# Layer-norm moments taken out of the first two projection steps of a hybrid attention and feed-forward kernel

## The chip, the cores and the metric

One core of one Trainium2 chip runs the whole program. The metric is the device time of one execution in microseconds (us). The engines are PE (TensorE, matrix products), DVE (VectorE), ACT (ScalarE), POOL (GpSimd) and SP (SyncE, which issues the DMAs in the loop).

## The reference

For each of 8 batches of x, 1024 tokens by 256 channels, four layers are added to x in turn, each on the layer norm of x:

```python
x = x + attn_a(_layernorm(x))   # one shared 16-wide query/key for all 16 heads (PRIV = 0), causal, V and O
x = x + ffn(_layernorm(x))      # fp4 block quantisation of inputs, weights and the hidden row, 256 -> 704 -> 256
x = x + attn_b(_layernorm(x))   # latent attention, 16 heads, content 16 + rope 32, causal
x = x + ffn(_layernorm(x))      # the same feed-forward again

def _layernorm(x, axis=-1, eps=1e-05):
    m = jnp.mean(x, axis=axis, keepdims=True)
    v = jnp.var(x, axis=axis, keepdims=True)
    return (x - m) / jnp.sqrt(v + eps)
```

## The kernel before, in words

The heads of attn_b are done in four groups of four. The program is a row of phases with a barrier between them. In the loop (`Fori`, three turns of eight phases) a phase is one **stretch**: `attend(g)` for head group g = 0 to 3 of the running batch as the main line, and beside it the side tasks of `tasks(n, old, new)`:

- First stretch (n = 0): `out_b` (output product of the batch before), `project(1)` (queries and keys of head group 1), then the back feed-forward `ff(XV, all 8 tiles)` of the batch before.
- Second stretch (n = 1): `project(2)`, then the first attention `att_a` of the next batch. SP stores the finished batch, copies XU to XV and loads the next batch into XU at the start of it.
- Third stretch (n = 2): `project(3)`, then `ff(XU, tiles 0 to 2)`. Fourth (n = 3): the rest of that feed-forward, `latents`, `project(0)`.

First-stretch phases with a back feed-forward occur seven times in the program (batches 0 to 6), and second-stretch phases with a first attention seven times too. The eighth of each kind is without.

`attend` has steps M (a block of scores for a row maximum, group 0 only), N (the maxima transposed into QX), E (scores, then exp on ACT), X (like M, for the next group, from E number 32 on) and O. M and X are a PE product into one of 5 or 3 PSUM banks and one `tensor_reduce` on DVE (L1500).

Every step of the main line and of the side tasks is a generator that yields a nominal time. `side_by_side` always takes the step with the lowest time, so the order of each engine's instructions is fixed when the program is built, and at run time each engine goes strictly through its own list. A side task has a start t0 and a length; `run_phase` multiplies all side lengths of a phase by one `stretch`, so that they fill the main line's nominal length.

Layer norm is `moments` on DVE (8 `bn_stats`, 8 `bn_aggr`, then a chain of 13 dependent 128x8 instructions ending in L1415, each waiting for the one before) and `normalise` on ACT (8 activations into XN, L1242). `project` gives each engine four rounds: PE products, two DVE multiplies with COS and SIN (L1676, L1678), a POOL add (L715), an ACT copy (L1367), a POOL subtract (L719), an ACT copy of the content part (L1372) and a DVE subtract (L1685). In the kernel before, `project` is handed `rows` in the first three stretches and then runs moments and normalise beside these rounds: of XV in the first, of XU for att_a in the second (after the load, by `wait_ge(loaded, 16)`), of XU for the feed-forward in the third.

## Time and profile before

| | |
|---|---|
| Median of 3 runs | 4359.75 us (4347.19 to 4368.43) |
| Profiled execution | 4358.71 us, its span 4357.0 us |
| PE, DVE, ACT, POOL busy | 76%, 64%, 35%, 40% |
| Mean granted TensorE clock | 0.883 of 2.4 GHz |
| The seven first stretches with a feed-forward | 172.7 to 179.4 us each |
| Six second stretches of the loop | 115.5 to 116.4 us each |

Stretches are told from one another by the DMA of QX (L566), the first thing that SP issues in each. "First stretch" below means the one from 1257 us, "second stretch" the one from 1433 us.

### The profile page before, as it was taken

How to read it: one execution, taken by the hardware profiler on the slowest of the kernel's cores; microseconds unless marked ns; L12 is line 12 of the kernel's file. 1: busy time of each engine (PE TensorE's matmuls, PEld its weight loads, DVE VectorE, ACT ScalarE, POOL GpSimd, SP SyncE). 2: the span in 40 equal slices, each digit the busy share in tenths (PEclk: the TensorE clock that was granted, in tenths of full speed). 3: DMA queues.
4: the chain of work that ended last, by engine and by line, in shares of the span. 5: the costliest groups of instructions: out<-in, count | busy, mean ns of one | idle time of the engine just before them, and what ended most of it. 6: DMA issues, size and time to landing. Idle time of an engine off the chain costs nothing.

```text
span 4357.0 us, 59090 instructions
## 1 busy us (share of the span) xinstructions
PE 3308.4 (76%) x21180; PEld 1758.7 (40%) x21180; DVE 2780.0 (64%) x6518; ACT 1538.3 (35%) x3108; POOL 1735.6 (40%) x2542
## 2 busy tenths in 40 slices
PE   5558877878778787688777877787877778778876
PEld 3323443444434344354343444344444443434324
DVE  6844584856759466585657757486584856759437
ACT  2214333333333433233333334333333333333342
POOL 2621152633526244361444515354152633526216
PEclk7768988989989898899988989889998989989987
DMA  2022101121020210302102111112101121020200
GB/s 61 1 61 66 31 10 37 35 66 37 3 67 4 66 37 3 71 3 64 37 11 63 44 25 37 37 35 66 32 8 37 35 66 37 3 67 5 74 21 10
DMA packets 96893, 160.47 MB, mean 37 GB/s; under 512 B 13904, under 2 KB 33232, under 8 KB 95568
## 3 DMA queue, kind: packets, MB, share of 16 engines
q1 hardware_dynamic: 94704, 155.76, 14.2%
q8 instruction: 171, 2.80, 0.3%
q14 instruction: 130, 1.06, 0.1%
q10 hardware_dynamic: 1888, 0.84, 0.1%
HBM read 81.05 MB, written 58.72 MB: 32 GB/s over the span
## 4 chain that ended last, share of the span: by engine, by line
PE 30%; DVE 24%; POOL 18%; issue 13%; DMA 7%; ACT 5%; SPq 1%; POOLq 1%; DVEq 0%; ACTq 0%; another core or an unknown queue 0%
DVE NM L1500 6%; POOL HQ L765 6%; POOL SC L759 3%; PE PS L1015 3%; PE PS L956 3%; DMA BIG<-content_parts_d 3%; PE PS L823 3%; PE PS L1088 2%; PE PS L858 2%; PE PS L1152 2%; PE PS L859 2%; POOL SC L715 2%; PE PS L887 2%; PE PS L841 1%; PE PS L1149 1%
## 5 line engine op out<-in xcount | busy, mean ns | idle before, releaser
L1228 ACT ACTIVATE BIG<-PS 128x512 f32<-128x512 f32 (+3 forms) x1536 | 711.6, 489 | 1110.2 <-PE PS L859 1106.2
L1500 DVE TENSOR_REDUCE NM<-PS 128x1 f32<-128x512 f32 (+3 forms) x1536 | 800.2, 547 | 205.1 <-PE PS L844 165.8
L841 PE MATMUL PS<-BIG 128*128 128x512 f16 (+3 forms) x1536 | 484.8, 348 | 250.3 <-DVE NM L1500 164.4
L858 PE MATMUL PS<-BIG 128*128 128x512 f16 (+3 forms) x1536 | 519.4, 345 | 135.6 <-ACT BIG L1228 50.4
L1015 PE MATMUL PS<-WGU_hi,SC 128*128 128x352 f16 x2048 | 488.9, 329 | 70.7 <-DVE SC L1616 48.3
L859 PE MATMUL PS<-QX,KX 128*128 128x512 f16 (+3 forms) x1536 | 515.2, 342 | 0.0
L687 POOL TENSOR_SCALAR_AFFINE_SELECT BIG<-BIG 128x512 f32<-128x512 f32 x256 | 175.6, 686 | 789.7 <-ACT BIG L1228 788.8
L715 POOL TENSOR_TENSOR SC<-SC 128x512 f32<-128x512 f32 x128 | 161.8, 1264 | 818.9 <-DVE SC L1678 818.9
L759 POOL TENSOR_TENSOR SC<-SC 128x352 f16<-128x352 f32 x256 | 238.2, 931 | 379.7 <-DVE SC L1444 379.2
L823 PE MATMUL PS<-BIG,VB 128*32 128x512 f32 (+3 forms) x3072 | 349.6, 529 | 42.7 <-POOL BIG L687 42.7
L841 PEld LDWEIGHTS PS<-BIG 128*128 128x128 f16 x1536 | 148.5, 100 | 486.7 <-DVE NM L1500 340.1
L1325 ACT ACTIVATE SC<-PS 128x768 f16<-128x768 f16 x256 | 207.3, 810 | 330.1 <-PE PS L1070 329.8
L858 PEld LDWEIGHTS PS<-BIG 128*128 128x128 f16 x1536 | 153.5, 100 | 409.1 <-ACT BIG L1228 159.9
L1015 PEld LDWEIGHTS PS<-WGU_hi,SC 128*128 128x128 f16 x2048 | 196.6, 102 | 232.7 <-issue 72.0
L1088 PE MATMUL PS<-WD_hi,SC 128*128 128x256 f16 x1536 | 257.2, 290 | 30.9 <-ACT SC L1325 30.0
L1015 PE MATMUL PS<-WGU_lo,SC 128*128 128x352 f16 x1024 | 251.7, 329 | 0.0
L844 PE MATMUL PS<-TRI,IDB 128*128 128x128 bf16 x1024 | 231.4, 229 | 0.0
L1319 ACT ACTIVATE SC<-PS 128x352 f32<-128x352 f32 x256 | 118.4, 462 | 275.7 <-PE PS L1015 269.9
L765 POOL TENSOR_TENSOR HQ<-SC,BMH 128x352 f16<-128x352 f16 x256 | 208.8, 815 | 0.0
L765 POOL TENSOR_TENSOR HQ<-SC,BMHT 128x352 f16<-128x352 f16 x256 | 199.8, 780 | 20.1
L1088 PEld LDWEIGHTS PS<-WD_hi,SC 128*128 128x128 f16 x1536 | 152.0, 104 | 100.9 <-ACT SC L1325 58.1
L1444 DVE TENSOR_TENSOR SC<-SC 128x352 f32<-128x352 f32 (+1 forms) x320 | 179.4, 561 | 8.6
(215 smaller groups left out, 6056.7 us busy)
## 6 DMA issues: line engine op xcount, KB each, us to landing
BIG<-rope_parts_d SPq DMA_DIRECT2D x192, 256.0 KB, 4.0
rope_parts_d<-SC SPq DMA_DIRECT2D x128, 256.0 KB, 2.4
BIG<-content_parts_d SPq DMA_DIRECT2D x128, 128.0 KB, 5.6
XU<-n_L_attn_a_hidden_states SPq DMA_DIRECT2D x8, 1024.0 KB, 6.4
content_parts_d<-SC SPq DMA_DIRECT2D x64, 128.0 KB, 2.4
XV<-XU SPq DMA_DIRECT2D x8, 1024.0 KB, 4.6
out_y<-XV SPq DMA_DIRECT2D x8, 1024.0 KB, 4.6
content_parts_d<-CLQ SPq DMA_DIRECT2D x32, 128.0 KB, 2.6
```

The lines of the kernel that those rows point to most:

```text
L715: po.tensor_tensor(RT[:, 2 * (n % 2), :], RT[:, 2 * (n % 2), :], RT[:, 2 * (n % 2) + 1, :], ALU.add).then_inc(rope_ready, 1)
L759: po.tensor_tensor(HV, H1, H2, ALU.subtract).then_inc(h_rounded, 1)
L765: po.tensor_tensor(blocks(HQ[:, i % 2, j, 0:HH]), blocks(HV), spread(scale, HH // BLK), ALU.mult).then_inc(hq_parts, 1)
L823: last = mm(PS[32 * s:32 * s + 32, 3 + c, q0 - 512 * c:512], VB[:, g % 2, kt, s, :], PT[:, n % 2, s, 0:q1 - q0], start=(kt == 0), stop=(kt ...
L841: last = mm(o[:, 0:w], q[:, s, qt * P:(qt + 1) * P], kk[:, s, k0:k1], start=True, stop=not diagonal)
L844: last = mm(o[:, w - P:w], IDB[:, :], TRI[:, :], start=False, stop=True)
L858: mm(o[:, 0:q1 - q0], kk[:, s, kt * P:(kt + 1) * P], q[:, s, q0:q1], start=True, stop=False)
L859: mm(o[:, 0:q1 - q0], KX[:, s, kt * P:(kt + 1) * P], QX[:, q0:q1], start=False, stop=True).then_inc(e_psum, 1)
L1015: last = mm(o[:, 0:HH], XQP[:, xh, at:at + P], WGU[wh][:, k, n0:n0 + HH], start=(n_mm == 0), stop=(n_mm == 5))
L1088: last = mm(o[:, 0:C], HQT[:, half, hh * 384 + j * P:hh * 384 + (j + 1) * P], WD[wh][:, 3 * half + j, :], start=(n_mm == 0), stop=(n_mm == ...
L1228: ac.activation(PT[:, n % 2, s, 0:q1 - q0], ring(u, kind)[:, 0:q1 - q0], ACT.Exp, scale=SCALE_B).then_inc(e_done, 1)
L1500: ve.tensor_reduce(out, o[:, 0:k1 - k0], AX.X, ALU.max, negate=True).then_inc(m_done, 1)
```

## The change

`project` gets rows in the third stretch alone. In the first stretch moments and normalise of XV move into the feed-forward, behind the projection: `ff_times` takes the branch that has them (first hidden half at 4.2 units, not 2.9), for any `first` that isn't "rows ready". In the second they move to the start of `att_a`, whose steps no longer begin 4 units early and whose length is 54, not 50. The sum of side lengths grows, so the factor of the first stretch falls from 0.988 to 0.946; that of the second stays at its cap of 1.2. Third and fourth stretches, prologue, and all data and arithmetic stay as they were.

```diff
--- before.py
+++ after.py
@@ -139,13 +139,13 @@
 
     ev, n = [], 2 * len(tiles)
     at = {}
-    if first and alone:
+    if first == "rows ready":
+        pair = [0.4, 1.4]
+        k0 = 2.9
+    elif first:
         pair = [1.7, 2.7]
         k0 = 4.2
         ev += [(0.0, "moments", 0), (1.15, "norm", 0)]
-    elif first:
-        pair = [0.4, 1.4]
-        k0 = 2.9
     else:
         k0 = 0.8
     t = k0
@@ -474,10 +474,9 @@
 
         OUT_B, LATENTS, ATT_A = ("out_b", (), 10.5), ("latents", (), 24.0), ("att_a", (), 54.0)
         LATENTS_NEXT = ("latents", (), 21.4)
-        ATT_A_NEXT = ("att_a", (), 50.0)
         XU_PARTS, XV_PARTS = [(tuple(range(n)), tuple(range(n, NT))) for n in (XU_FIRST, XV_FIRST)]
 
-        ROWS_FF, ROWS_A = [(XV, 1.2, 7.0, 0.8), (XU, 0.5, 7.0, 0.8)], (XU, 8.0, 13.0, 0.18)
+        XU_ROWS = (XU, 0.5, 7.0, 0.8)
 
         def project_group(g, beside=True, rows=None):
 
@@ -489,13 +488,13 @@
         def tasks(n, old, new):
 
             if n == 0:
-                return ([OUT_B] if old else []) + [project_group(1, True, ROWS_FF[0] if old else None)] + \
+                return ([OUT_B] if old else []) + [project_group(1)] + \
                     ([feed_forward(XV, XV_PARTS[0], True)] if old else [])
             if n == 1:
                 return ([feed_forward(XV, XV_PARTS[1], False)] if old and XV_PARTS[1] else []) + \
-                    [project_group(2, True, ROWS_A if new else None)] + ([ATT_A_NEXT] if new else [])
+                    [project_group(2)] + ([ATT_A] if new else [])
             if n == 2:
-                return [project_group(3, True, ROWS_FF[1] if new else None)] + ([feed_forward(XU, XU_PARTS[0], True)] if new else [])
+                return [project_group(3, True, XU_ROWS if new else None)] + ([feed_forward(XU, XU_PARTS[0], "rows ready")] if new else [])
             return [feed_forward(XU, XU_PARTS[1], False), LATENTS_NEXT, project_group(0)] if new else []
 
         def run_phase(eng, p, group, todo, library):
@@ -689,8 +688,6 @@
                                              channel_multiplier=-1).then_inc(causal_done, 1)
 
             def att_a(t0, k, before):
-                if before:
-                    t0 -= 4.0 * k
                 yield t0 + 12 * k
                 pool.wait_ge(xn_ready, NT)
                 if not before:
@@ -889,9 +886,6 @@
                 last.then_inc(o_psum, 1)
 
             def att_a(t0, kf, before):
-                if before:
-                    t0 -= 4.0 * kf
-
                 def fold():
                     for mb in range(KC):
                         for ib in range(KC):
@@ -1257,8 +1251,6 @@
                     act.wait_ge(fold_psum, 2)
                     ac.activation(WV[:, :, :], PS[:, 4, :].rearrange("p (k n) -> p k n", k=KC),
                                   ACT.Copy).then_inc(fold_ready, 1)
-                if before:
-                    t0 -= 4.0 * k
                 yield t0 + 4.2 * k
                 if before:
                     act.wait_ge(rlo_ready, 4)
@@ -1282,8 +1274,7 @@
                         ac.activation(VA[:, 2 * p:2 * p + 2, 0:C], B6.rearrange("p (t n) -> p t n", t=2),
                                       ACT.Copy).then_inc(va_ready, 1)
 
-                norm = [] if before else [normalise(XU, t0 + 4.3 * k, 0.5 * k)]
-                yield from side_by_side(*norm, transposed(), shared())
+                yield from side_by_side(normalise(XU, t0 + 4.3 * k, 0.5 * k), transposed(), shared())
                 for n, (kt, c) in enumerate(E_CHUNKS):
                     yield t0 + (29.9 + 0.9 * n) * k
                     q0, q1, _ = e_range(kt, c)
@@ -1299,7 +1290,7 @@
 
             def ff(xb, tiles, first, alone, t0, k, before):
                 steps = ff_steps(xb, tiles, first, alone, t0, k, before)
-                if not (first and alone):
+                if not first or first == "rows ready":
                     return steps
                 return side_by_side(normalise(xb, t0 + 1.15 * k, 0.15 * k), steps)
 
@@ -1523,9 +1514,10 @@
 
             def att_a(t0, k, before):
                 if before:
-                    t0 -= 4.0 * k
-                else:
-                    yield from moments(XU, t0, 4 * k)
+                    yield t0
+                    dve.wait_ge(loaded, 16)
+                yield from moments(XU, t0, 4 * k)
+                if not before:
                     dve.wait_ge(fold_psum, 2)
                     ve.tensor_tensor(BO[:, :], BO[:, :], PS[:, 3, 256:512], ALU.add).then_inc(bias_ready, 1)
                 for p in range(4):
@@ -1686,12 +1678,7 @@
                                                 ALU.mult, ALU.subtract).then_inc(lo_ready, 1)
 
                 def moments_of(xb, start):
-                    yield t0 + start * k
-                    if xb is XV:
-                        dve.wait_ge(o_added, NT)
-                    elif rows is ROWS_A:
-                        dve.wait_ge(loaded, 16)
-                    yield from moments(xb, t0 + start * k, 5.0 * k, 1.0 if rows is ROWS_A else X_UP)
+                    yield from moments(xb, t0 + start * k, 5.0 * k, X_UP)
 
                 yield from side_by_side(ropes(), content_low(), *([moments_of(*rows[:2])] if rows else []))
 
```

The order of the instructions, where the prediction speaks of it. Both kernels' line numbers differ by some lines.

First stretch of the loop, DVE, around the moments of XV. NM rows are M reduces, COS, SIN, CLQ and CHK rows the projection's. Before:

```order
L1500 TENSOR_REDUCE NM<-PS 128x1
L1406 BN_STATS ST<-XV 128x6 x2
L1500 TENSOR_REDUCE NM<-PS 128x1
L1685 SCALAR_TENSOR_TENSOR CLQ<-PS,SC 64x512
L1410 BN_AGGR MV<-ST 128x2 x8
L1676 TENSOR_TENSOR SC<-PS,COS 128x512
L1678 TENSOR_TENSOR SC<-PS,SIN 128x512
L1500 TENSOR_REDUCE NM<-PS 128x1
L1413 TENSOR_SCALAR S<-MV 128x8
L1395 TENSOR_SCALAR S<-S 128x8
```

With the change (the first row is the projection's last on DVE):

```order
L1677 SCALAR_TENSOR_TENSOR SC<-PS,CHK 64x512
L1491 TENSOR_REDUCE NM<-PS 128x1 x2
L1397 BN_STATS ST<-XV 128x6 x2
L1491 TENSOR_REDUCE NM<-PS 128x1
L1397 BN_STATS ST<-XV 128x6 x3
L1491 TENSOR_REDUCE NM<-PS 128x1
L1397 BN_STATS ST<-XV 128x6 x2
L1491 TENSOR_REDUCE NM<-PS 128x1
L1397 BN_STATS ST<-XV 128x6
L1401 BN_AGGR MV<-ST 128x2 x8
L1491 TENSOR_REDUCE NM<-PS 128x1
L1404 TENSOR_SCALAR S<-MV 128x8
```

The statistics stood between the projection's first and second round; now all of them stand behind its last instruction, with 10 M reduces from the projection's last row to the first quantisation of the feed-forward (six of them in this piece).

Second stretch, ACT, around normalise of XU. BIG rows are exps of E steps, the CHK row is the projection's last; XT is the copy of the first transposed pair. Before:

```order
L1228 ACTIVATE BIG<-PS 128x384 x3
L1228 ACTIVATE BIG<-PS 128x512
L1367 ACTIVATE SC<-SC 128x512
L1372 ACTIVATE CHK<-PS 64x512
L1228 ACTIVATE BIG<-PS 128x512
L1242 ACTIVATE XN<-XU,S 128x256
L1228 ACTIVATE BIG<-PS 128x512
L1242 ACTIVATE XN<-XU,S 128x256 x4
L1228 ACTIVATE BIG<-PS 128x512
L1242 ACTIVATE XN<-XU,S 128x256 x3
```

With the change:

```order
L1358 ACTIVATE SC<-SC 128x512
L1363 ACTIVATE CHK<-PS 64x512
L1222 ACTIVATE BIG<-PS 128x512 x3
L1222 ACTIVATE BIG<-PS 128x256 x4
L1222 ACTIVATE BIG<-PS 128x512
L1236 ACTIVATE XN<-XU,S 128x256 x2
L1222 ACTIVATE BIG<-PS 128x512
L1236 ACTIVATE XN<-XU,S 128x256
L1264 ACTIVATE XT<-PS 128x512
```

One exp stood between the projection's last copy and the first normalised tile; now eight do, and the copy of XT comes after three tiles and not after eight.

Second stretch, PE, from the last row of products of att_a (SC,XN and SC, 128x257) to the first of the last four E steps. BIG alone is an X step, BIG with QX,KX an E step, TRI the mask of an X. Before:

```order
L956 MATMUL PS<-SC,XN 128x257 x2
L956 MATMUL PS<-SC 128x257 x6
L841 MATMUL PS<-BIG 128x512
L844 MATMUL PS<-TRI,IDB 128x128
L858 MATMUL PS<-BIG 128x256
L859 MATMUL PS<-QX,KX 128x256
L841 MATMUL PS<-BIG 128x512
L841 MATMUL PS<-BIG 128x128
L844 MATMUL PS<-TRI,IDB 128x128
L841 MATMUL PS<-BIG 128x512
L841 MATMUL PS<-BIG 128x256
L844 MATMUL PS<-TRI,IDB 128x128
```

With the change:

```order
L820 MATMUL PS<-BIG,VB 32x384 x4
L950 MATMUL PS<-SC,XN 128x257 x2
L950 MATMUL PS<-SC 128x257 x6
L838 MATMUL PS<-BIG 128x512
L838 MATMUL PS<-BIG 128x384
L841 MATMUL PS<-TRI,IDB 128x128
L838 MATMUL PS<-BIG 128x512 x2
L841 MATMUL PS<-TRI,IDB 128x128
```

Nine X steps stood behind att_a's last products (five of them are among the rows of before), and now four do; five more X steps stand beside att_a's row maxima (15, not 10).

## Rows read from the trace of the kernel before

**Rows 1.** The page, busy engines and the group of M and X reduces.

```profile
PE 3308.4 (76%) x21180; PEld 1758.7 (40%) x21180; DVE 2780.0 (64%) x6518; ACT 1538.3 (35%) x3108; POOL 1735.6 (40%) x2542
...
L1500 DVE TENSOR_REDUCE NM<-PS 128x1 f32<-128x512 f32 (+3 forms) x1536 | 800.2, 547 | 205.1 <-PE PS L844 165.8
```

**Rows 2.** Timeline, SP: start, length, queue, line, what. First issue of three stretches.

```profile
1257.01 0.49 SPq L566 DMA_DIRECT2D QX<-CLQ  x1
...
1432.77 0.49 SPq L566 DMA_DIRECT2D QX<-CLQ  x1
...
1548.95 0.49 SPq L566 DMA_DIRECT2D QX<-CLQ  x1
```

**Rows 3.** Windows: length; busy PE, PEld, DVE, ACT, POOL; clock; DMA share; GB/s.

```profile
1257.00:1433.00 176.00, 140.44 (x952) 80.07 (x953) 143.08 (x332) 57.81 (x111) 90.32 (x136) 0.90 0.10 23
1433.00:1549.00 116.00, 92.71 (x523) 49.67 (x519) 56.33 (x133) 43.21 (x95) 21.47 (x26) 0.93 0.22 62
```

**Rows 4.** Timeline, DVE, first stretch: projection, moments of XV, first quantisation.

```profile
1274.64 0.69 DVE L1676 TENSOR_TENSOR SC<-PS,COS 128x512 f32<-128x512 f32 x1 [0.28 <-PE PS L1149]
...
1280.06 0.62 DVE L1410 BATCH_NORM_AGGREGATE MV<-ST 128x2 f32<-128x6 f32 x8
...
1282.12 1.26 DVE L1413 TENSOR_SCALAR S<-MV 128x8 f32<-128x8 f32 x1
...
1284.23 1.03 DVE L1400 SCALAR_TENSOR_TENSOR S<-S 128x8 f32<-128x8 f32 x1
...
1286.50 0.17 DVE L1415 SCALAR_TENSOR_TENSOR S<-MV,S 128x8 f32<-128x8 f32 x1
...
1287.51 0.67 DVE L1685 SCALAR_TENSOR_TENSOR CLQ<-PS,SC 64x512 f16<-64x512 f32 x1
...
1298.98 0.68 DVE L1685 SCALAR_TENSOR_TENSOR SC<-PS,CHK 64x512 f16<-64x512 f32 x1 [2.02 <-ACT CHK L1372]
...
1301.58 0.67 DVE L1424 TENSOR_REDUCE BMX<-XN 128x32 f32<-128x512 f32 x1
```

**Rows 5.** Timeline, POOL, at the time of the slow rows of group 4.

```profile
1282.09 1.26 POOL L715 TENSOR_TENSOR SC<-SC 128x512 f32<-128x512 f32 x1 [2.59 <-DVE SC L1678]
1284.09 1.15 POOL L719 TENSOR_TENSOR SC<-SC 128x512 f16<-128x512 f32 x1 [0.74 <-ACT SC L1367]
```

**Rows 6.** Timeline, DVE, the program's first stretch, whose projection has no rows.

```profile
303.70 0.69 DVE L1676 TENSOR_TENSOR SC<-PS,COS 128x512 f32<-128x512 f32 x1 [4.85 <-PE PS L1149]
...
322.02 0.68 DVE L1685 SCALAR_TENSOR_TENSOR SC<-PS,CHK 64x512 f16<-64x512 f32 x1 [0.86 <-ACT CHK L1372]
```

**Rows 7.** Timeline, DVE, a third stretch: first and last instruction of the moments' chain.

```profile
521.45 0.15 DVE L1413 TENSOR_SCALAR S<-MV 128x8 f32<-128x8 f32 x1
...
523.85 0.17 DVE L1415 SCALAR_TENSOR_TENSOR S<-MV,S 128x8 f32<-128x8 f32 x1
```

**Rows 8.** Timeline, DVE, second stretch: projection, and moments of XU.

```profile
1436.47 0.67 DVE L1676 TENSOR_TENSOR SC<-PS,COS 128x512 f32<-128x512 f32 x1
...
1446.22 0.67 DVE L1676 TENSOR_TENSOR SC<-PS,COS 128x512 f32<-128x512 f32 x1
...
1452.15 1.73 DVE L1406 BATCH_NORM_STATS2 ST<-XU 128x6 f32<-128x256 f32 x5 [4.66 <-DMA XU<-n_L_attn_a_hidden_states]
...
1461.21 0.17 DVE L1415 SCALAR_TENSOR_TENSOR S<-MV,S 128x8 f32<-128x8 f32 x1
1461.30 0.68 DVE L1685 SCALAR_TENSOR_TENSOR SC<-PS,CHK 64x512 f16<-64x512 f32 x1
```

**Rows 9.** Timeline, ACT then PE, second stretch: first XT copy, first shared product.

```profile
1466.84 0.59 ACT L1272 ACTIVATE XT<-PS 128x512 f32<-128x512 f32 x1
...
1470.05 1.59 PE L930 MATMUL PS<-XT,WSH 128*128 128x256 f32 x4
```

**Rows 10.** Windows, columns as in group 3: parts of the first and second stretch.

```profile
1301.00:1315.00 14.00, 7.94 (x36) 3.44 (x37) 12.68 (x28) 1.49 (x2) 7.65 (x11) 0.53 0.47 106
1324.00:1365.00 41.00, 40.06 (x307) 22.86 (x305) 34.54 (x71) 24.17 (x47) 34.27 (x52) 0.96 0.01 2
1494.00:1507.00 13.00, 9.76 (x61) 3.79 (x61) 11.41 (x24) 3.76 (x7) 0.30 (x1) 1.00 0.01 1
1537.00:1549.00 12.00, 7.24 (x59) 3.15 (x57) 6.71 (x16) 2.85 (x8) 1.27 (x2) 0.89 0.00 0
```

## The prediction

> **What bounds the kernel now.** I read the page first: no engine is full over the whole span; PE is busy 76% and DVE 64%, and the largest single group on DVE is the M and X reduces, at 547 ns each [rows 1]. Such shares are averages over stretches with different limits, so I went on to the phases. The QX issues of SP cut the span into stretches: the first takes 1432.77 - 1257.01 = 175.8 us, the second 116.2 us [rows 2]. The windows of these two tell them apart: in the first DVE is busy 143.1 of 176 us, in the second PE 92.7 of 116 us and DVE only 56.3 [rows 3]. Cut finer, the first has a part before its E steps in which DVE is the full engine (12.7 of 14 us), and then a part of E steps where PE is (40.1 of 41 us) [rows 10]. The second has a mixed middle, with DVE at 11.4 of 13 us where att_a's row maxima stand, and a tail in which neither is full (PE 7.2, DVE 6.7 of 12 us) [rows 10]. Last I read the timelines around the moments, since the change moves instructions and removes none: what counts is who stands behind the moments in each queue. All prices below are for one phase; each of the two kinds occurs seven times.
>
> **First stretch.** *The projection gets shorter.* Now it runs from its first COS multiply at 1274.64 to the end of its last subtract at 1298.98 + 0.68 = 1299.66, so 25.0 us, with the moments inside [rows 4]. The same projection without rows stands in the program's very first stretch: 303.70 to 322.02 + 0.68 = 322.70, 19.0 us, with the M steps beside it as here [rows 6]. That is -6.0 us. The reason is visible: the second subtract into CLQ waits in DVE's queue until the chain has ended (1286.50, then 1287.51) [rows 4].
>
> *The moments now cost their full time.* Eight statistics: five take 1.73 us [rows 8], so eight 2.8. Aggregates 0.6 [rows 4]. The chain takes either 1286.50 + 0.17 - 1282.12 = 4.55 us, as here [rows 4], or 523.85 + 0.17 - 521.45 = 2.57 us, as in a third stretch [rows 7]. The difference lies in two instructions of 1.26 and 1.03 us [rows 4], which start within 0.15 us after a POOL instruction of 1.26 and 1.15 us and end with it [rows 5]. Behind the projection POOL has nothing to do until the first quantisation, so I take 2.6 us, and 4.6 as the upper bound. The Trainium skill, SBUF — State Buffer, section "Who interferes with whom", says that a DVE instruction in a two-port mode or with two SBUF inputs and a GpSimd instruction exclude one another through a shared port pair, the later one blocked until the first ends. By that rule the chain is free of it once POOL is idle; by the row of this stretch alone it would keep its 4.55 us, and the sum would be 7 x 2.0 = 14 us higher.
>
> *The M steps in between.* From the first COS to the first quantisation DVE's list has 17 M reduces now and 23 with the change (13 in the projection, 10 behind it). So the way to the first quantisation, now 1301.58 - 1274.64 = 26.9 us [rows 4], becomes 19.0 + 10 x 0.55 + 2.8 + 0.6 + 2.6 = 30.5 us: +3.6. The six extra reduces (3.3 us) are then missing later, where DVE is nearly full [rows 10]; because the first hidden half also waits for POOL, ACT and PE in turn, I give back 2.1 us of the 3.3 (bounds 0 and 3.3). Normalise costs nothing: its first two tiles (about 0.6 us each, like the XT copy in [rows 9]) run under four M reduces of 2.2 us; without that cover it would be 1.2 us. Result at the first hidden half: +1.5 us.
>
> *Behind that.* The E steps begin right behind the first hidden half and not after the second has begun. They are a PE stage [rows 10] with the same products as before, so it can take back up to the 1.5 us. Against that, PE stands still while DVE does the moments: the five banks are full, and for the 2.6 us chain nothing is freed. In the old order the part right behind ran at a granted clock of 0.53, hence mostly at the lower of the two levels [rows 10]; I expect the same there, and up to 2 us more if the low clock reaches into the E steps. I take +0.5. **Sum of the first stretch: +2.0 us, bounds -1.5 (all reduces given back, E steps start early) and +6 (chain 4.6, nothing given back, some of the clock).**
>
> **Second stretch.** *The projection.* DVE now waits 4.66 us for the load of XU inside the projection, and the statistics stand ahead of the CHK subtract [rows 8]. The first two rounds take (1446.22 - 1436.47) / 2 = 4.88 us each, so four take 19.5, and without the wait the last subtract ends at about 1456.0 instead of 1461.30 + 0.68 = 1461.98 [rows 8]. The load has landed at 1452.15 [rows 8], so the moved wait costs nothing; the margin is 3.8 us, and SP's queue isn't touched by the change.
>
> *Moments behind it:* 2.8 + 0.6 + 2.6 = 6.0 us, ready at 1462.0, against 1461.21 + 0.17 = 1461.38 [rows 8]: +0.6. Under them ACT and PE do eight exps where now they do one. *Normalise.* Now the first copy of XT starts 5.5 us after the moments' end (1466.84), behind all eight tiles, and the first shared product 8.7 us after it (1470.05) [rows 9]. With the change three tiles and one exp stand ahead (four times about 0.55 = 2.2 us) plus the transposes and their hand-overs, about 0.8: copy at +3.0. With the same 3.2 us from copy to product that gives 1468.2: -1.8 us for att_a's products.
>
> *Row maxima and tail.* Before the row maxima 33 E steps are out, not 29; beside them there are 15 X steps, not 10. Five more reduces at 0.55 are +2.7 us where DVE is full [rows 10], less the three E steps that are gone from there (about 1 us): +1.7. The tail behind att_a's last products loses five of nine X steps: -2.7 us at most, -2.2 taken, since the tail's time is also the E steps' [rows 10]. **Sum: -1.8 + 1.7 - 2.2 = -2.3 us, bounds -5 and +3** (upper: the low clock during PE's pause keeps the products where they are, and the tail gives nothing).
>
> **The sum.** 7 x (2.0 - 2.3) = -2.1 us on a profiled execution of 4358.7 us with a span of 4357.0; that stands 1.0 us below the median of the runs. Forecast: 4359.75 - 2.1, rounded 4358 us. A change of 0.5%, about what a measurement of this kernel can tell from none, is 21.8 us or 3.1 us for a pair of stretches.
>
> **Rivals.**
>
> *A. No measurable change*, as summed: the two stretches cancel. Chance 0.55.
>
> *B. Slower: the first stretch pays for serial moments on its full engine.* The moments filled idle time of a projection that is bound by hand-overs (0.28 and 2.02 us of waiting shown even with them in [rows 4]); behind it nothing overlaps the chain. If the given-back reduces don't shorten the way to the first hidden half and the second stretch gains only 0.5: +5 - 0.5 = 4.5 us a pair, 7 x 4.5 = +32, so 4391 us. It decides once the first stretch loses over 3.1 us more than the second gains. For it: the first hidden half moves from 2.9 to 4.2 units in the table of times, and DVE at 12.7 of 14 us. Against: 6.0 us of projection are freed, by a row of the same program [rows 6]. Chance 0.27.
>
> A variant of B is the clock. The granted clock was 0.53 right behind the old waits [rows 10]. The Trainium skill, TensorE: Matmul & The Clock Gate, section "HAM oscillation — how this bites in real kernels", says that a wait of PE can bring the clock down to half, so that the work behind it starts slow. In this kernel it would cost 2 us where a low stretch of about 4 us of products is added, 7 x 2 = +14 us in the first stretches alone.
>
> *C. Faster: less collision.* The first stretch ends even (chain 2.6 us, E steps start earlier on a PE that is full), the second gains 4.5: 7 x -4.5 = -32, so 4328 us. For it: both slow chains vanish and the load's wait is out of the projection. Against: the row maxima and X steps get denser on DVE. Chance 0.17.
>
> *D. The order doesn't matter at all*, since each stretch is bound by sums that don't change (143 us of DVE, 93 of PE): within 1 us of 4360. It is within A in its sign, and its chance (0.01) is small, since the two stretches have 33 and 23 us without their fullest engine [rows 3].
>
> **How the numbers follow.** The likeliest case is A, so its time is the forecast; its own range is 4338 to 4379. The range for 8 in 10 reaches into B and C: B's bounds (6 + 3) x 7 = +63 have little weight, so I stop at 4390; below, at 4335. Chances: slower 0.27, faster 0.17, and the rest, A with D, 0.56.
>
> **What the profile after would show.** Right, if the first stretch's projection takes 19 to 21 us, the chain 2.6 us in both kinds, the first quantisation comes 3 to 4 us later after the first COS than now, the last projection subtract in the second stretch comes about 19.5 us after its first COS, the first shared product 1 to 3 us earlier after the QX issue, and stretches of about 178 and 114 us. Wrong, if the first hidden half moves by over 4 us, if the row maxima of att_a take over 3 us longer, or if the third and fourth stretches change, on which I count nothing.

## The result, and the profile after

The changed kernel took 4333.4 us in the median of ten runs, the kernel before 4358.3 in ten on the same chip: ratio 0.9942, interval 0.9931 to 0.9954, so 25 us or 0.58% faster. 4358 was forecast, in a range of 4335 to 4390; the time lies 1.6 us outside it on the fast side, and the chance given to that side was 0.17.

The profiled execution was the fastest of its ten, 4318.5 us, 15 us under their median. So stretches read from this profile overstate the change by some 1.5 us a pair of stretches: they are 5.1 us a pair shorter, and the medians give 25 / 7 = 3.6. The busy times are nearly those of before [rows 1]: no work has gone, and most of what went is idle time.

```profile
PE 3287.8 (76%) x21180; PEld 1739.0 (40%) x21180; DVE 2758.5 (64%) x6518; ACT 1535.8 (36%) x3108; POOL 1734.6 (40%) x2542
```

The window of the second stretch, and of three parts of the first: the moments, the first E steps, and the rest of them up to the tail (columns as in [rows 3]):

```profile
1417.00:1528.00 111.00, 90.91 (x522) 48.84 (x522) 54.55 (x133) 43.10 (x95) 21.48 (x26) 0.97 0.23 65
1281.00:1295.00 14.00, 6.71 (x20) 1.47 (x20) 13.42 (x48) 4.04 (x8) 1.27 (x3) 0.50 0.57 132
1309.00:1350.00 41.00, 37.62 (x296) 20.58 (x294) 36.91 (x75) 22.09 (x44) 33.96 (x52) 1.00 0.01 2
1350.00:1407.00 57.00, 46.32 (x361) 27.95 (x358) 53.99 (x134) 17.81 (x32) 33.97 (x59) 1.00 0.00 1
```

The pair shown has shrunk from 175.8 and 116.2 us [rows 2] to 173.3 and 111.1. Over all seven trips, that is the seven stretches of each kind, QX issue to QX issue, the means are 175.7 and 115.8 us before, 174.4 and 112.0 after; the third and fourth stretches kept theirs (107.0 and 123.4 before, 107.2 and 123.3 after). So the second stretch got clearly shorter, and the first no longer, where 2.0 us more was forecast.

**First stretch.** DVE, the projection's first row and last, the chain, the first quantisation:

```profile
1261.57 0.69 DVE L1668 TENSOR_TENSOR SC<-PS,COS 128x512 f32<-128x512 f32 x1 [1.49 <-PE PS L1143]
...
1280.11 0.68 DVE L1677 SCALAR_TENSOR_TENSOR SC<-PS,CHK 64x512 f16<-64x512 f32 x1 [1.39 <-ACT CHK L1363]
...
1286.91 0.16 DVE L1404 TENSOR_SCALAR S<-MV 128x8 f32<-128x8 f32 x1
...
1289.32 0.17 DVE L1406 SCALAR_TENSOR_TENSOR S<-MV,S 128x8 f32<-128x8 f32 x1
...
1291.67 0.68 DVE L1415 TENSOR_REDUCE BMX<-XN 128x32 f32<-128x512 f32 x1
```

The projection takes 19.2 us instead of 25.0, the chain 2.6 instead of 4.55, and the first quantisation starts 30.1 us after the first COS instead of 26.9 [rows 4]. Up to here the stretch goes as forecast. The table follows it to its end; each number is a mean over the seven trips, us after the QX issue, and the tail runs from the end of the last M or X reduce on DVE to the next QX issue:

```
                       first COS  first quant.  first E step  last reduce ends  tail   stretch
before                   18.2        44.6          66.8           163.3         12.4    175.7
changed                  18.0        48.1          65.5           163.9         10.5    174.4
first stretch alone      18.4        48.5          65.9           164.6         10.3    175.0
statistics twice         17.9        50.7          68.2           167.1         10.2    177.3
chain clear of POOL      18.2        45.2          68.0           164.8         12.4    177.2
```

The E steps begin 1.3 us earlier, not later. The first hidden half did come later, by 3.0 us (its first instruction on DVE behind the gate's products, 58.1 to 61.1). But E steps stood behind the start of the second hidden half before, and stand ahead of it now. From the first quantisation to the first E step DVE has 12 M reduces instead of 17, since five more stand ahead of it now, and 24 other instructions instead of 33. That part shrinks from 22.2 to 17.4 us. The stage of E steps, which now has the rest of that hidden half in it, takes 1.9 us more (96.5 to 98.4), so at the last reduce the change has cost 0.6 us.

Then the tail gives 1.9. The rows show one place in ACT's queue for it; no run moves that place alone. Before, ACT:

```profile
1420.91 0.28 ACT L1228 ACTIVATE BIG<-PS 128x128 f32<-128x128 f32 x1 [0.37 <-PE PS L859]
1422.89 0.81 ACT L1325 ACTIVATE SC<-PS 128x768 f16<-128x768 f16 x1 [1.70 <-PE PS L1070]
1423.60 0.27 ACT L1228 ACTIVATE BIG<-PS 128x128 f32<-128x128 f32 x1
```

With the change, ACT:

```profile
1407.72 0.49 ACT L1222 ACTIVATE BIG<-PS 128x128 f32<-128x128 f32 x2 [0.43 <-PE PS L856]
1409.70 0.81 ACT L1316 ACTIVATE SC<-PS 128x768 f16<-128x768 f16 x1 [1.49 <-PE PS L1064]
```

The stretch's last exp stood behind the copy of the feed-forward's last transposed group and waited with it; now it stands ahead (the second of the pair at 1407.72), because the feed-forward's list has moved 1.3 units. The mask on POOL and PE's last products with VB follow. Those products, before:

```profile
1424.63 0.65 PE L823 MATMUL PS<-BIG,VB 128*32 128x128 f32 x8 [1.78 <-POOL BIG L687]
```

and with the change:

```profile
1409.59 0.66 PE L820 MATMUL PS<-BIG,VB 128*32 128x128 f32 x8
```

That is 167.6 us and 165.8 us after the QX issue: 1.8 us earlier, about the tail's gain. *first_only*, which has the same first stretch, shows the same tail (10.3 us).

**Second stretch.** DVE, first COS, last subtract, statistics, end of the chain:

```profile
1420.82 0.67 DVE L1668 TENSOR_TENSOR SC<-PS,COS 128x512 f32<-128x512 f32 x1
...
1440.64 0.68 DVE L1677 SCALAR_TENSOR_TENSOR SC<-PS,CHK 64x512 f16<-64x512 f32 x1 [2.96 <-ACT CHK L1363]
1441.25 2.69 DVE L1397 BATCH_NORM_STATS2 ST<-XU 128x6 f32<-128x256 f32 x8
...
1447.08 0.17 DVE L1406 SCALAR_TENSOR_TENSOR S<-MV,S 128x8 f32<-128x8 f32 x1
```

The last subtract starts 19.8 us after the first COS instead of 24.8 [rows 8], and the moved wait for the load isn't seen. The moments are ready 30.1 us after the QX issue (28.6 before), later by 1.5 where 0.6 was forecast. What was not priced stands under them, on ACT. Before:

```profile
1458.70 0.58 ACT L1228 ACTIVATE BIG<-PS 128x512 f32<-128x512 f32 x1
1461.41 0.60 ACT L1242 ACTIVATE XN<-XU,S 128x256 f32<-128x256 f32 x1 [2.14 <-DVE S L1415]
...
1462.39 2.06 ACT L1242 ACTIVATE XN<-XU,S 128x256 f32<-128x256 f32 x4
```

and with the change:

```profile
1440.51 2.69 ACT L1222 ACTIVATE BIG<-PS 128x512 f32<-128x512 f32 x7
1444.34 0.60 ACT L1222 ACTIVATE BIG<-PS 128x512 f32<-128x512 f32 x1 [1.14 <-PE PS L856]
1447.34 1.09 ACT L1236 ACTIVATE XN<-XU,S 128x256 f32<-128x256 f32 x2 [2.40 <-DVE S L1406]
...
1449.70 0.60 ACT L1264 ACTIVATE XT<-PS 128x512 f32<-128x512 f32 x1 [0.30 <-PE PS L873]
```

ACT waits in both, but before, exps whose E steps were done stood behind the waiting tile, and PE waited for these exps before it could go on. PE before (the first row is the E step that waited for such an exp):

```profile
1462.55 0.40 PE L858 MATMUL PS<-BIG 128*128 128x256 f16 x1 [2.83 <-ACT BIG L1228]
...
1466.73 0.39 PE L858 MATMUL PS<-BIG 128*128 128x256 f16 x1 [1.13 <-ACT BIG L1228]
```

and with the change, where it waits once, for the tile itself, and has done the E steps that depend on these exps already:

```profile
1448.57 1.09 PE L873 MATMUL PS<-IDF,XN 128*128 128x128 f32 x4 [3.84 <-ACT XN L1236]
...
1452.37 1.03 PE L924 MATMUL PS<-XT,WSH 128*128 128x256 f32 x4
```

The first shared product starts 35.3 us after the QX issue instead of 37.3 [rows 2, 9]; over all seven trips the means are 35.6 and 37.0. From there to the last RDA (the reciprocal ahead of att_a's last addition) the way is 67.6 us in both kernels. The row maxima, first to last on DVE, take 11.7 us instead of 10.3 with the five more X reduces among them, but the four rounds of products ahead of them are 0.8 us shorter, and the way from them to the last RDA 1.0 us. In the tail four reduces are left behind att_a's last addition, in one piece:

```profile
1520.49 2.34 DVE L1491 TENSOR_REDUCE NM<-PS 128x1 f32<-128x512 f32 x4
1526.32 0.26 DVE L1508 RECIPROCAL RD<-PS 128x16 f32<-128x16 f32 x1 [3.48 <-PE PS L864]
```

Before, eight stood there, and the first RD came 8.5 us after the start of the first reduce, not 5.8:

```profile
1538.33 1.81 DVE L1500 TENSOR_REDUCE NM<-PS 128x1 f32<-128x512 f32 x4
1540.80 2.35 DVE L1500 TENSOR_REDUCE NM<-PS 128x1 f32<-128x512 f32 x4 [0.66 <-PE PS L841]
1546.82 0.26 DVE L1517 RECIPROCAL RD<-PS 128x16 f32<-128x16 f32 x1 [3.67 <-PE PS L867]
```

From the last RDA to the end that makes 8.3 us here instead of 11.2. It is 8.3 in three of the seven trips, at a granted clock of 0.97 over the stretch, and 9.2 in the other four (0.93 to 0.95); the mean is 8.9 against 11.2, and *second_only*, with the same second stretch, has 9.2 in all seven. So of the 3.8 us that the second stretch lost in this profile about 0.4 go with the clock of this execution, and 3.4 stand in both.

### The profile page after: what moved, and what is told of

Read it like the earlier page. It is cut to its first block, busy times and chain, and to the rows that moved or that the text cites. A ratio compares the mean times of both kernels' runs of the same rounds, so it can differ in the third digit from the quotient of the medians.

```text
span 4316.8 us, 59090 instructions
## 1 busy us (share of the span) xinstructions
PE 3287.8 (76%) x21180; PEld 1739.0 (40%) x21180; DVE 2758.5 (64%) x6518; ACT 1535.8 (36%) x3108; POOL 1734.6 (40%) x2542
## 4 chain that ended last, share of the span: by engine, by line
PE 33%; DVE 29%; POOL 14%; issue 11%; ACT 6%; DMA 5%; SPq 1%; POOLq 0%; ACTq 0%; DVEq 0%; another core or an unknown queue 0%
DVE NM L1491 8%; POOL HQ L762 4%; PE PS L1009 4%; PE PS L820 3%; DMA BIG<-content_parts_d 3%; PE PS L1082 3%; PE PS L855 3%; PE PS L1146 3%; PE PS L950 2%; PE PS L856 2%; POOL SC L712 2%; POOL SC L756 2%; PE PS L884 2%; PE PS L1143 2%; PE PS L838 1%
## 5 line engine op out<-in xcount | busy, mean ns | idle before, releaser
L1222 ACT ACTIVATE BIG<-PS 128x512 f32<-128x512 f32 (+3 forms) x1536 | 700.6, 489 | 1023.9 <-PE PS L856 1021.6
```

What stands on the lines that cost most here:

```text
L1222: ac.activation(PT[:, n % 2, s, 0:q1 - q0], ring(u, kind)[:, 0:q1 - q0], ACT.Exp, scale=SCALE_B).then_inc(e_done, 1)
```

## The experiments

The ratio is to the kernel before on the same chip, with its 95% interval, five rounds each; *changed* has ten runs. "First" and "second" are means of the seven stretches of one profile. The other columns are of the fourth of the seven second stretches, us after the QX issue: first copy of XT; first and last shared product group; the last pair of the eight row biases on DVE; the last RDA; the end.

```
run                 ratio  interval          first  second | XT    first  last  bias  RDA    end
before              1                        175.7  115.8  | 34.0  37.2   54.4  60.1  104.8  116.1
changed             0.9942 0.9931 to 0.9954  174.4  112.0  | 32.6  35.3   51.3  57.7  102.8  111.1
second_only         0.9942 0.9927 to 0.9957  175.0  112.4  | 32.6  35.6   51.6  58.0  103.1  112.4
first_only          0.9987 0.9976 to 0.9997  175.0  116.2  |
rows_after_load     1.0014 1.0003 to 1.0025  175.7  115.7  | 33.7  36.9   54.3  59.9  104.7  115.5
later_att_a         0.9990 0.9979 to 1.0000  175.5  115.3  | 38.7  40.5   56.5  61.2  106.3  115.5
later_no_stall      1.0018 1.0009 to 1.0027  175.2  115.7  | 38.6  40.5   56.5  61.1  106.3  115.5
one_piece_later     1.0015 1.0005 to 1.0025  176.4  115.1  | 32.7  35.9   53.7  57.8  103.9  114.7
spread_normalise    0.9954 0.9940 to 0.9968  176.5  113.3  | 30.7  34.2   51.2  56.9  101.7  113.1
norm_at_once        0.9931 0.9919 to 0.9944  174.6  112.7  | 34.7  35.8   51.8  58.2  103.3  111.6
a_early2            0.9890 0.9875 to 0.9906  174.9  110.4  | 33.0  35.3   51.8  56.4  100.7  110.7
early2_str80        0.9829 0.9806 to 0.9853  175.9  105.1  | 32.6  35.3   47.1  49.0   96.9  104.2
early2_str70        0.9847 0.9834 to 0.9860  175.4  105.2  | 32.4  34.7   46.7  48.8   92.8  105.0
a_str80             0.9862 0.9845 to 0.9879  175.4  106.5  | 33.1  36.8   48.6  53.2  100.8  106.1
before_str80        0.9893 0.9879 to 0.9908  175.6  106.7  | 33.8  37.8   49.3  51.3   97.5  106.9
```

Kernels with the first stretch of before show means of 175.0 to 176.5 us for it, so one profile's mean of that stretch is known to about 0.8 us; the second stretch, where its program is the same, came out at 115.7 to 116.2 and at 112.0 to 112.4.

Where a ratio and the two columns don't agree, the third stretch is much of the reason. Its program is the same in all these kernels, and yet single ones last from 104.3 us (granted clock 0.95) to 110.3 us (0.84); those between go mostly, not strictly, with the clock. One of *a_str80* and one of *before_str80*, same 547 products, 83.66 and 86.82 us of PE at 0.87 and 0.84:

```profile
1517.04:1624.04 107.00, 83.66 (x547) 39.94 (x547) 74.70 (x180) 41.76 (x83) 53.18 (x76) 0.87 0.16 38
1519.54:1629.66 110.12, 86.82 (x547) 40.77 (x547) 74.86 (x180) 41.68 (x83) 53.27 (x76) 0.84 0.15 37
```

**Each half of the change alone.** *second_only* keeps the first stretch as before and changes the second:

```
+XU_ROWS, XV_ROWS = (XU, 0.5, 7.0, 0.8), (XV, 1.2, 7.0, 0.8)
-[project_group(1)] + ([feed_forward(XV, XV_PARTS[0], True)] if old else [])
+[project_group(1, True, XV_ROWS if old else None)] + ([feed_forward(XV, XV_PARTS[0], "rows ready")] if old else [])
 ...  (moments_of has its start and its wait for o_added back)
```

> The change in the second stretch alone (moments and normalise of XU behind the projection, att_a later by 4 units); the first stretch as before. Theory S (the gain is the second stretch's, the first is even): the seven second stretches are 3 to 5 us shorter, 4332 us. Theory F (the second stretch has only the 2.3 us that were forecast and the first gives the rest): 4342 us.

*first_only* is the other half:

```
-[project_group(1, True, ROWS_FF[0] if old else None)] + ([feed_forward(XV, XV_PARTS[0], True)] if old else [])
+[project_group(1)] + ([feed_forward(XV, XV_PARTS[0], "own rows")] if old else [])
 ...  (ff_times and ff take the branch with moments for "own rows" too)
```

> The change in the first stretch alone (moments and normalise of XV behind the projection); the second as before. Theory S: the delay of 2 to 4 us at the first hidden half is given back in the E steps, within 6 us of before, 4358 us. As forecast on record: +2.0 us a stretch, 4372 us. Theory F: 4350 us or less.

The second stretch holds the whole measured gain: 0.9942 alone, the same as both. The first alone gives 0.0013 (0.8 us a stretch), hardly told from none; it isn't 2.0 us slower. Theory S had the times of both. Its mechanism for the first, a delay given back in the E steps, isn't what the rows show: the first E step comes 0.9 us earlier there (65.9), and the last reduce 1.3 us later (164.6).

**Which part of the second stretch's edit.** First the load's wait: the statistics stay beside the projection, behind the landing of the load.

```
-ROWS_FF, ROWS_A = [...], (XU, 8.0, 13.0, 0.18)
+ROWS_FF, ROWS_A = [...], (XU, 10.6, 13.0, 0.18)
```

> The kernel before, but the moments of XU beside the projection start at 10.6 units and not 8.0, so that only the last subtract of the projection stands behind statistics and nothing of it behind the wait for the load. Normalise and att_a stay where they are. Theory L (the wait for the load inside the projection was the price): about 3 to 4 us of each second stretch, 4335 us. Theory O (the order behind it, normalise among the transposes and the X steps spread, is the gain): at most 1 us a stretch, 4352 us or more.

Theory L fell. The projection ends 5 us earlier and nothing comes of it: ACT now reaches the first tile sooner and waits longer, and PE with it. ACT, then PE, of this run:

```profile
938.77 0.60 ACT L1242 ACTIVATE XN<-XU,S 128x256 f32<-128x256 f32 x1 [4.22 <-DVE S L1415]
```

```profile
939.91 0.39 PE L858 MATMUL PS<-BIG 128*128 128x256 f16 x1 [4.91 <-ACT BIG L1228]
```

Then att_a's later list, first with the rows as they were (*later_att_a*), then with both edits (*later_no_stall*):

```
-    if before:
-        t0 -= 4.0 * k        (in all four engines' att_a; length 50.0 -> 54.0)
```

> The kernel before with rows beside the projection, but all of att_a behind its normalise starts 4 units later, so that 33 E steps stand before the row maxima and four X steps behind the last products, as in the change. Theory L: nothing, 4358 us. Theory O: the tail's 2 to 3 us a stretch come from this alone, 4338 to 4345 us.

> Second stretch of the kernel before with two edits: XU's statistics stand beside the projection but behind the landing of the load (start 10.6 units instead of 8.0), and att_a's list begins right behind the projection's (4 units later). Each edit alone left the stretch at 115.4 and 115.8 us against 116.2 in that profile. Theory one (the two edits need one another: a later list is only good when the projection doesn't stall): XT's first copy at 32.5 to 34 us after the QX issue, the tail from the first RDA of the last tile to the end under 9 us, stretch 112 to 113 us, ratio 0.994 to 0.995. Theory two (the moments' and normalise's own place behind the projection makes the gain): first copy still over 36 us, stretch 114.5 to 115.5, ratio 0.998 to 0.9995.

The tail shrinks by 2 us as it should (from 11.3 to 9.2 behind the last RDA), but the first product comes 3.3 us later (the way between the two is 1.8 us shorter), and the stretch gains 0.5. With the load's wait gone as well it is no better: theory one fell. So the gain isn't in list and wait alone; what is left is where normalise stands in ACT's queue. Two runs part that in two:

```
 rows_after_load, and
-norm of XU in the projection's list, 13.0 + 0.18 t
+one_piece_later:   14.5 + 0.01 t (three exps ahead, then all eight tiles)
+spread_normalise:  in att_a's list beside the transposes, 0.5 units apart
```

> Second stretch of the kernel before, statistics beside the projection behind the landing of the load, att_a's list as before, XU's eight tiles normalised in one piece, but behind three exps that stood behind its first tile (in the run with the statistics behind the load ACT waited 4.22 us for S in front of them, and PE 4.91 us for an exp). It differs from that run only in what stands ahead of the first tile, and from the run with normalise among the transposes only in what stands ahead of XT's first copy. Theory one (ACT's wait for the moments must not stand in front of ready exps): PE's longest wait there is under 4.9 us and ends at the transposes, stretch 113 to 114.2, ratio 0.9955 to 0.997. Theory two (the copy of XT behind eight tiles is what costs): first copy at 33 us, stretch 115 to 115.5, ratio 0.999 to 1.001.

> Second stretch of the kernel before, statistics beside the projection behind the landing of the load, att_a's list 4 units early as before, but XU is normalised among att_a's transposes (half a unit apart) and not all eight tiles in one piece. Theory one (list and stall): the first copy of XT comes 1 to 2 us earlier, the tail keeps its 11 us, stretch 114.5 to 115.5, ratio 0.998 to 1.000. Theory two (normalise in ACT's queue makes the gain): first shared product at 34 to 35 us after the QX issue, stretch under 113.5, ratio 0.995 to 0.997.

The programs of PE, DVE and POOL in this stretch are the same in *rows_after_load*, in *one_piece_later* and in *spread_normalise*; only ACT's order differs. Three exps stand ahead of the first tile in the one and four in the other, so the expectation's "only" was off by one exp; mainly they differ in how many tiles stand ahead of XT's first copy, eight or three. ACT of *one_piece_later*, then of *spread_normalise*:

```profile
939.19 4.04 ACT L1242 ACTIVATE XN<-XU,S 128x256 f32<-128x256 f32 x8 [3.26 <-DVE S L1415]
943.66 0.58 ACT L1272 ACTIVATE XT<-PS 128x512 f32<-128x512 f32 x1
```

```profile
938.36 1.09 ACT L1242 ACTIVATE XN<-XU,S 128x256 f32<-128x256 f32 x2 [3.06 <-DVE S L1414]
939.62 0.59 ACT L1242 ACTIVATE XN<-XU,S 128x256 f32<-128x256 f32 x1
940.72 0.60 ACT L1272 ACTIVATE XT<-PS 128x512 f32<-128x512 f32 x1 [0.51 <-PE PS L876]
```

Exps ahead alone bring 0.6 us of stretch (115.7 to 115.1) and no measured time; in the profiles the third stretches were 1.3 us longer (108.8 against 107.5). The copy behind three tiles brings 1.8 more (113.3) and a ratio of 0.9954. That is four fifths of the change's gain by the order of ACT's queue and the load's wait, and the wait alone gave nothing. Of the two theories it is the second, mostly, with the one exp. The reverse was tried in the changed kernel, all tiles nearly at once:

```
-normalise(XU, t0 + 4.3 * k, 0.5 * k)
+normalise(XU, t0 + 4.3 * k, (0.18 if before else 0.5) * k)
```

> The changed kernel with XU's eight tiles normalised 0.18 units apart in the second stretch, so that the first copy of XT stands behind all or nearly all of them. Theory one (list and stall): the first shared product comes 1 to 2 us later, the stretch 0 to 1 us longer (112 to 113), ratio 0.994 to 0.996. Theory two (normalise's order makes the gain): stretch 114.5 to 116, ratio 0.998 to 1.000.

There it costs 0.7 us of stretch, and in time nothing (0.9931, interval overlapping that of the change): XT's copy is 2.1 us later, the first product only 0.5, since PE fills the wait. So the copy's place is worth 1.8 us with the early list and 0.7 at most with the later one. Early list, rows beside and spread tiles give 113.3; the change gives 112.0, and 112.4 in *second_only*. The remaining 0.9 to 1.3 us came with the later list and the moments behind the projection together; they weren't parted. The later list gave nothing without them (*later_no_stall*).

**How late the list should stand.** The changed kernel with att_a 2 units early, and the moments with it:

```
+    if before:
+        t0 -= 2.0 * k        (in all four engines' att_a)
```

> The changed kernel with att_a's list, its moments too, 2 units (1.8 steps) earlier than right behind the projection, halfway to the list of before. Theory one (the later list shortens the tail): tail from the last RDA to the end 9 to 10 us instead of 8.3, stretch 113 to 114, ratio 0.995 to 0.9965. Theory two (the time of the list doesn't matter, only the order moments, normalise, copy): stretch 112, ratio 0.994; if its earlier products are worth their time, 111, ratio 0.9925.

Faster than the change: 0.9890. The tail grew to 10.0 us, as theory one said, but the row biases end 1.3 us and the last RDA 2.1 us earlier. Neither theory had this. With the same list, att_a's units stretched or squeezed:

```
-STRETCH = {..., "att_a": 0.75}
+STRETCH = {..., "att_a": 0.80}    (early2_str80; 0.70 in early2_str70)
```

> The changed kernel with att_a's list 2 units early (which alone gave 0.989, stretch 110.4) and att_a spread wider over the attention steps, 0.80 instead of 0.75 steps a unit. Fewer X steps stay behind att_a's last products. Theory one (the tail bounds): tail from the last RDA to the end under 9 us instead of 10.1, stretch 109 to 110, ratio 0.987 to 0.989. Theory two (att_a's own chain of products and row maxima bounds the stretch): last RDA 1 to 3 us later, stretch 111 to 112.5, ratio 0.991 to 0.994.

> The same with att_a denser, 0.70 steps a unit instead of 0.75; more X steps stay behind its last products. Theory one (the tail bounds): tail 11 to 13 us, stretch 111 to 113, ratio 0.991 to 0.995. Theory two (att_a's own chain bounds): last RDA 2 to 4 us earlier, stretch 108.5 to 110, ratio 0.986 to 0.989.

Both are faster, 0.9829 and 0.9847, though they go opposite ways; both theories of both runs missed. What they share is that the four product groups take 12 us from first to last and not 16. ACT and then PE of *a_early2*, second round of the products:

```profile
950.67 0.28 ACT L1226 ACTIVATE BIG<-PS 128x128 f32<-128x128 f32 x1 [2.69 <-PE PS L858]
950.84 0.47 ACT L1277 ACTIVATE SC<-PS,BSA 128x256 f16<-128x256 f32 x1
```

```profile
947.69 1.10 PE L928 MATMUL PS<-XT,WSH 128*128 128x256 f32 x4 [0.94 <-DVE SC L1537]
948.63 1.89 PE L937 MATMUL PS<-WV,XT 128*128 128x256 f32 x8
950.36 0.22 PE L857 MATMUL PS<-BIG 128*128 128x128 f16 x1
...
952.85 1.10 PE L928 MATMUL PS<-XT,WSH 128*128 128x256 f32 x4 [1.66 <-ACT XT L1270]
```

The shared products were out at 948.8, but their copies (SC with BSA) stand on ACT behind an exp whose E step (950.36) stands on PE behind the second product group. So the copies come 2 us late, and with them the row biases on DVE and the next copy of XT on ACT. PE waits for the biases (0.94) and for that copy (1.66). A round takes 5.16 us. *early2_str80*, the same two views:

```profile
943.10 0.27 ACT L1226 ACTIVATE BIG<-PS 128x128 f32<-128x128 f32 x1
943.53 0.47 ACT L1277 ACTIVATE SC<-PS,BSA 128x256 f16<-128x256 f32 x1 [0.17 <-PE PS L928]
```

```profile
941.84 0.23 PE L857 MATMUL PS<-BIG 128*128 128x128 f16 x1
...
942.40 1.10 PE L928 MATMUL PS<-XT,WSH 128*128 128x256 f32 x4
...
945.73 1.03 PE L928 MATMUL PS<-XT,WSH 128*128 128x256 f32 x4
```

The E step stands ahead of the products, its exp is ready, and the next round starts 3.3 us later. This is read from the rows; no run moves one E step alone. Last, 0.80 on each order of the moments:

> The changed kernel with att_a spread over 0.80 instead of 0.75 steps a unit, its list right behind the projection. With the list 2 units early, 0.80 gave 0.983 where 0.75 gave 0.989, since the four rounds of products took 12 us instead of 16. Theory one (0.75 interleaves the rounds badly with the E steps, whatever the start): first to last product 12 us, stretch 106 to 109, ratio 0.985 to 0.989. Theory two (the early start is what makes room): first to last product 15 to 16 us, stretch 111 to 112.5, ratio 0.993 to 0.995.

> The kernel before with the same 0.80 instead of 0.75, rows beside the projection as they were. Theory one (the interleaving of att_a's rounds is a gain of its own, apart from the moments): first to last product 12 to 13 us instead of 17.2, stretch 110 to 112.5, ratio 0.989 to 0.994. Theory two (ACT's wait for the moments bounds the products in this order): stretch 115 to 116, ratio 0.998 to 1.000.

In *a_str80* theory one held in all its figures. The second stretch takes 106.5 us with the changed order and 106.7 with that of before. With the rounds untangled the order of the moments is worth nothing in this stretch: what the change gained in it is part of what 0.75 cost. In *before_str80* theory one had the ratio, but not the stretch (110 to 112.5 expected). By the fourth trip its 9.2 us against the kernel before are 5.7 in the rounds, 3.7 between the last product group and the last row biases and 1.9 in the tail, less 0.6 by which the first product is later and 1.5 on the way from the biases to the last RDA: the rounds are the largest part, not all. The two ratios still differ (0.9862 and 0.9893), and in the profiles the third stretch does (107.2 and 109.7 us), by the clock shown above; why the clock was lower there stays open.

**First stretch.** XV's statistics issued twice in the changed kernel, which changes no value:

```
+for t in range(NT) if xb is XV else ():
+    ...
+    chain[0].go(ve.bn_stats(ST6[:, t, :], xb[:, t, :]))
+if xb is XV:
+    chain[0].wait()
```

> The changed kernel with XV's eight statistics issued twice in the first stretch, which adds 8 x 0.35 = 2.8 us of DVE work ahead of the first quantisation and changes no result. Theory one (a delay at the first hidden half is given back in the stage of E steps, which PE bounds): first hidden half 2.5 to 3.5 us later, end of the stretch 0 to 1 us later, ratio 0.994 to 0.996. Theory two (serial moments are paid in full, as the forecast's slower rival had it): end of the stretch 2.5 to 3 us later, 7 x 2.8 = 20 us in all, ratio 0.998 to 0.999.

The table of the first stretches shows 2.6 us more at the first quantisation, 2.7 at the first E step, 3.2 at the last reduce, 2.9 at the end; by the ratios it is 2.4 a stretch. Theory two holds and theory one fell. Serial DVE work ahead of the E steps is paid nearly in full; the stage in which PE is full gives nothing back, and behind it stands a part in which DVE is, 54.0 of 57 us in the windows of the changed kernel. Last, the chain of before put between COS and SIN, where POOL is idle:

```
-yield t0 + dt * 10 / 12
+yield t0 + dt * 10 / 12 + (-0.7 * dt / 5.0 if xb is XV else 0.0)
```

> The kernel before with the chain of XV's moments 0.7 units earlier in the first stretch, so that it stands between the second COS and SIN multiply of the projection, where POOL has nothing to do. All else as before; same 13 instructions. Theory one (the slow rows of 1.26 and 1.03 us, which start beside POOL's two additions, are what the first stretch gained by the change): chain 2.57 instead of 4.55 us, the first E step 1 to 2 us earlier after the QX issue (before: 66.8 in the phase shown, after: 65.2), first stretches 1 to 2 us shorter, ratio 0.9970 to 0.9985. Theory two (the projection that waits for nobody makes the gain, the collision ran in time that DVE had to wait anyway): chain 2.57, first E step within 0.5 us of before, ratio 0.999 to 1.001.

The chain takes 2.6 us, and the kernel is slower, 1.0035 (1.0021 to 1.0049). DVE of this run:

```profile
1288.01 0.17 DVE L1415 SCALAR_TENSOR_TENSOR S<-MV,S 128x8 f32<-128x8 f32 x1
...
1291.30 0.68 DVE L1685 SCALAR_TENSOR_TENSOR CLQ<-PS,SC 64x512 f16<-64x512 f32 x1 [1.40 <-ACT SC L1372]
1293.86 0.69 DVE L1676 TENSOR_TENSOR SC<-PS,COS 128x512 f32<-128x512 f32 x1 [1.88 <-PE PS L1152]
```

The projection's waits on DVE sum to 6.2 us here (these two, 0.86 and 2.02) and to 4.4 before (0.85, 1.51 and 2.02): of the 2.0 us taken out of the chain 1.8 come back as waits. But the edit does two things: it takes the chain from beside POOL, and it makes SIN, and so POOL, ACT and PE behind it, late by the chain. The first E step comes 1.2 us later than before, 68.0. Part of it may be the clock, 0.82 and not 0.91 in the first 19 us of the projection. Both theories missed: the collision's end gave nothing in this place, and the time isn't that of before either. What the collision alone costs stays open.

## Why the prediction was wrong

**The order of moves was read rightly, and most local prices too.** Projection 19.2 us (19.0 forecast), chain 2.6 in both stretches, first quantisation, from the first COS, 3.2 us later in the trip shown and 3.7 in the mean of seven (3.6), load wait harmless, first product 1.4 us earlier in the mean and 2.0 in the trip shown (1.8), row maxima 1.4 us longer by themselves (1.7), tail 2.4 us shorter in the mean (2.2). The third and fourth stretches stayed.

**First stretch: the part "Behind that" failed.** The sum was +2.0 us. Measured are -0.7 with this half alone (-0.8 by its ratio) and -1.3 in the changed kernel's profile, its fastest execution; one profile's mean is known to about 0.8. Three steps of it failed. First, the sum gave back 2.1 us of the extra reduces on the way to the first hidden half; only one reduce (11 stand there instead of 12), about 0.5 us, came back, and that half was 3.0 us later and not 1.5. Second, the prediction saw that the E steps would begin ahead of the second hidden half and put no price on it. They begin 1.3 us earlier than before, 0.9 in *first_only*, where +2.0 was summed; that is the largest miss of the stretch. Third, the tail gives 1.9 us, which no term held: I stopped at the E steps, though the list of the feed-forward moves 1.3 units and its last copy changes places with the last exp. Against these two stands the stage of the E steps, 1.9 us longer. That it could take back a delay was wrong as well: *xv_stats_twice* pays 2.9 us of 2.8 in its profile, 2.4 by its ratio.

**Second stretch: the +1.7 us for the row maxima didn't reach the last RDA.** -2.3 was forecast; -3.8 stands in the changed profile, -3.4 with this half alone, and 25 us in seven trips, 3.6, by the ratio of *second_only*. The sum was -1.8 + 1.7 - 2.2. In the changed profile it is -1.4 for the first product, 0.0 from there to the last RDA, and -2.4 behind it. The row maxima are longer by 1.4 us, nearly as priced, but the rounds of products ahead of them are 0.8 us shorter and the way behind them 1.0, and neither had a term. Nor had the eight exps under the moments: the size of "Normalise" was about right, and its account was not. It priced the copy of XT by the tiles ahead of it alone and took the moments 0.9 us too early.

What the gain is made of, by the steps from one run to the next: load wait 0.1, exps ahead 0.6, copy behind three tiles 1.8, and 0.9 to 1.3 for the later list with the moments behind the projection. They are steps of one path of edits, not independent prices, since the copy's place is worth 0.7 at most in the changed order.

**The rivals.** C was nearest, 4328 us against 4333.4: first stretch about even, second -4.5. Of its grounds, the earlier E steps are seen. The lost collision brought nothing in *chain_free*, which moves SIN as well and so doesn't settle it; the load's wait is refuted by *rows_after_load*. A fell narrowly, with 0.58% (0.46 to 0.69) against its bound of 0.5%: its two terms did not cancel, since the first stretch had no loss. B's mechanism exists (*xv_stats_twice* with +2.9 us shows a serial price), but the freed projection and the earlier E steps had paid for it.

**The clock.** In the window with the moments the granted clock was 0.50, the lower level, with PE busy 6.7 of 14 us. It fell at about 1281 us, after PE had waited 0.96 and 2.15 us for reduces and ahead of the wait of 2.70 for the chain. In the 14 us behind the moments' window it was 0.66, in the window of the E steps 1.00. The Trainium skill, TensorE: Matmul & The Clock Gate, section "HAM oscillation — how this bites in real kernels", says that work behind a wait of PE can start slow; the trace agrees, but the 2 us of the variant of B don't show. From the first COS to the first E step it took 47.5 us in all seven trips, whether the 14 us with the moments ran at 0.50 or at 0.56, with DVE busy 13.4 of 14 us.

The Trainium skill, SBUF — State Buffer, section "Who interferes with whom", says that a DVE instruction in a two-port mode or with two SBUF inputs and a GpSimd instruction that reads SBUF exclude one another through a shared port pair. All chains in the profiles of both kernels agree: 2.6 us where POOL was idle, 4.0 and 4.5 us where it worked for the projection beside them.

## What to carry to other kernels

On an in-order queue, ask of every instruction that waits long what stands behind it and is ready already, and who waits for that; here, by the rows, one exp ahead of or behind a copy was worth 2 us at the end of a stretch, and E steps ahead of a product group 4 us over four rounds. Follow a moved list to the end of its stretch: a term of 1.9 us lay 120 us behind the moved instructions. And before crediting a gain to an order, try another spacing: at 0.80 steps a unit the same change gave nothing in the stretch in which it had gained most, while the spacing alone gave 9 us there; *early2_str80*, 0.9829, beats both kernels. And look at the granted clock of the stretches that weren't touched before reading a difference of 0.3% as the edit's.

## What the runs showed that I had not expected

A DVE instruction blocked beside POOL (1.26 us instead of 0.16) was no loss that moving it could win back: the kernel with the chain moved away was 0.35% slower. The third stretch, with not one instruction changed, lasted from 104.3 us at a granted clock of 0.95 to 110.3 at 0.84. Widening att_a from 0.75 to 0.80 and squeezing it to 0.70 both shortened the second stretch from 110.4 to 105.1 and 105.2 us. And the way from first COS to first E step took 47.5 us in all seven first stretches of the changed kernel, where it scattered from 47.7 to 49.3 before.
